# A two-layer decoder on one core: two narrow attentions run as one pipe, q and k made a round earlier, second expert weights loaded in the wide stage

## Chip, cores and metric

The program runs on one core of a Trainium2 chip. The metric is the time on the device in microseconds (us), from launch to the last output; three runs of the kernel before took 1066.50, 1066.52 and 1068.87, so the median is 1066.5. A core has five engines with a queue of instructions each: TensorE (PE; its weight loads are PEld), VectorE (DVE), ScalarE (ACT), GpSimd (POOL) and SyncE (SP, which here only starts transfers). They run on their own and meet at semaphores.

## What is computed

Six residual steps on `x` of 16 batches by 128 tokens by 128 features, each on a layer-normalised input:

```python
x = x + L0_attn(ln(x))          # one head, scores times the cosine of another score
x = x + L0_xattn(ln(x), ctx)    # 16 heads of 8: "cross attention", X0 below
x = x + L0_ffn(ln(x))           # 16 heads of 8, causal (C0 below), then 8 experts, top 2
x = x + L1_attn(ln(x))          # 16 heads of 8, linear attention
x = x + L1_xattn(ln(x), ctx)    # 16 heads of 64: "wide" below
x = x + L1_ffn(ln(x))           # 8 experts, top 2
```

The two steps that the change touches most:

```python
# X0: q from x, k and v from ctx; token i sees keys up to i
scores = einsum('bhqd,bhkd->bhqk', q @ Wq.T, k @ Wk.T) / sqrt(8) * log(16)
scores = scores - max(scores)                  # the max is taken before the mask
num = exp(where(future, -inf, scores)); attn = num / (sum(num) + 1)
out = (attn @ v) @ Wo.T

# C0, the attention inside L0_ffn: z is x normalised a second time, times ln1_w plus ln1_b
q, k, v = split(z @ Wqkv + bqkv)
attn = softmax(where(causal, q k^T / sqrt(8), min))
u = x + (attn @ v) @ Wo + bo                   # then layer norm and experts
```

## The kernel before

Each step is a stage; all five engines go through the stages in the same order, and a stage starts on an engine when the stage before is complete (`after_previous`). One batch fills the 128 partitions. Stages X0 and C0 have one function per engine (`pe_narrow`, `act_narrow`, `pool_narrow`, `dve_narrow`, and `sp_narrow` for the context loads), called once with `X0` and once with `C0`. Each runs `iteration(i, par)` for rounds i = -3 to 16. Some rounds are written out, rounds 3 to 12 stand in a hardware loop of pairs (`skewed`). The order of work is written by hand in the order of the `if there(...)` blocks of a round; waits name how many batches a semaphore must have counted. A round works on several batches at once. In round i:

- TensorE: scores of batch i+1 (L792, four groups of 4 heads, each on 32 of the 128 rows of the array; in C0 then the causal mask, added as a matmul with the identity, L797), transposes of probabilities of batch i (L820, 4 times 4 heads), output projection of i-1 (L825; in C0 its bias as a matmul of one row, L827), values times probabilities (L838), projections of i+2 (L846 k, L847 q, L848 v; in C0 the bias of v as one row, L850), heads turned back (L856), transposes of context and normalised tokens of i+3 (L866, L867).
- VectorE: denominators and `merged` of i-1 (L1021 to L1029), statistics of i+3 (L1035, L1038), the two halves of the softmax of i+1: peak (L1003) and subtraction (L1007), 8 heads each; the residual add of i-1 (L1056 in X0, L1058 in C0), the normalisation of i+3 (L1012). In C0 the second statistics of i+3 stand between the halves.
- ScalarE: copies of turned probabilities `probsT` (L887), exponentials of the first half (L880), `headsT` (L905), k, q and values of i+2 (L912 to L921), exponentials of the second half (L880 again), `both` of i+3 (L929 in X0, L931 in C0).
- GpSimd: reciprocal roots (L963 to L971), in X0 zeroing of the future in each half of the probabilities (L955), and `wide` of i+2 (L980): k repeated for four heads and masked, from which TensorE makes the scores of i+2 in the next round.

PSUM has eight banks: scores in 0 to 3, turned probabilities in 4 and 5, heads and `both` in 6, projections in 5, output in 7. After C0 come the experts (M0; 39 blocks of 128 tokens), linear attention, the wide attention, the experts again (M1). The weights of M1 overwrite those of M0 in `wall`: `sp_second_wall` (L1763 to L1766) sends 17 transfers as soon as the last block of M0 has its output. In linear attention GpSimd gathers the expert outputs of each batch with indirect transfers (L1194) and VectorE adds them to x (L1224).

## Time and profile before

| | |
|---|---|
| median of 3 runs | 1066.5 us |
| profiled execution, its span | 1076.0, 1074.3 us |
| busy share of the span: PE, PEld, DVE, ACT, POOL | 75%, 61%, 62%, 48%, 39% |
| stretch 96 to 245 us (X0): busy PE, DVE, ACT, POOL | 111.1, 104.6, 93.7, 64.9 us |
| stretch 257.9 to 404.8 us (rounds of C0): the same | 122.4, 101.1, 87.6, 37.8 us |
| stretch 552 to 634 us (linear attention): the same | 47.4, 51.0, 27.9, 46.0 us |
| wide stage: transposes of batches 1, 2, 3 on PE at | 644.3, 654.7, 668.1 us |

"Busy" is the time in which an engine worked on any instruction; matmuls are pipelined, so a busy TensorE is not one at its peak. The granted clock is the share of full speed (2.4 GHz) that TensorE was given; it has two levels, 1.2 and 2.4 GHz. A row that says `[0.81 <-POOL wide L980]` means: the engine was idle for 0.81 us before this instruction, and GpSimd's instruction of line 980 that writes `wide` let it go.

### The profile page before, as it was taken

Reading aid. Unit: us, or ns where it says so; the run is one execution under the profiler, and the core shown is the slowest. Engines: PE = TensorE matmul, PEld = TensorE weight load, DVE = VectorE, ACT = ScalarE, POOL = GpSimd, SP = SyncE. Lnnn points to the kernel's source line nnn. Section 1 sums busy time; section 2 is a strip of 40 time slices with the busy share of each in tenths; the row PEclk is TensorE's granted clock in tenths of the full one; section 3 lists DMA queues with packets and bytes.
Section 4 is the critical chain, followed back from the end, with each engine's and each line's share of the span. In section 5 each row is a group of like instructions: output and inputs, shape, how many; then the busy total and the mean of one; then the engine's idle time right before and its main releaser. Section 6 shows DMA issues by size and latency. Waiting matters only on the chain.

```text
span 1074.3 us, 20742 instructions
## 1 busy us (share of the span) xinstructions
PE 805.7 (75%) x6625; PEld 657.8 (61%) x6625; DVE 663.7 (62%) x1648; ACT 520.7 (48%) x1219; POOL 414.4 (39%) x519
## 2 busy tenths in 40 slices
PE   4756787875888887589946669999999994667740
PEld 3544455552555556478833458989998983566640
DVE  3855787754676675666636747666667666744434
ACT  2432677662665564335524436655665651233433
POOL 3241445432222211085226713233323230587753
PEclk9986899996999998689977989999999995699985
DMA  7400000000000001022252100000000001011132
GB/s 212 142 1 10 9 8 8 6 1 1 2 1 0 0 1 40 1 60 65 53 180 57 30 13 9 4 7 5 5 2 5 0 12 29 26 41 43 43 79 65
DMA packets 45678, 34.26 MB, mean 32 GB/s; under 512 B 5362, under 2 KB 40890, under 8 KB 45612
## 3 DMA queue, kind: packets, MB, share of 16 engines
q1 hardware_dynamic: 40268, 23.85, 7.7%
q0 software_dynamic: 4768, 9.32, 3.5%
q8 instruction: 35, 0.57, 0.2%
q10 hardware_dynamic: 576, 0.26, 0.1%
q14 instruction: 31, 0.25, 0.1%
HBM read 25.61 MB, written 8.26 MB: 32 GB/s over the span
## 4 chain that ended last, share of the span: by engine, by line
PE 49%; DVE 15%; issue 11%; POOL 11%; ACT 7%; DMA 4%; DVEq 1%; POOLq 0%; SPq 0%; ACTq 0%
PE bank L1381 6%; PE bank L1342 5%; PE bank L820 5%; PE bank L792 4%; PE bank L1715 3%; ACT probsT L887 3%; PE bank L1367 3%; PE bank L1398 3%; POOL xb L1846 3%; PE bank L1724 2%; PE bank L1354 2%; POOL wide L980 2%; POOL yo L1852 2%; DMA xb<-xn,row_from 2%; PE bank L838 2%
## 5 line engine op out<-in xcount | busy, mean ns | idle before, releaser
L1803 ACT ACTIVATE hidden<-bank,wring 128x128 f32<-128x128 f32 x312 | 89.0, 368 | 146.4 <-PE bank L1715 146.4
L1500 POOL TENSOR_TENSOR probs<-probs,den 128x512 f32<-128x512 f32 x64 | 65.8, 1040 | 161.9 <-DVE den L1537 161.9
L1846 POOL DMA_INDIRECT xb<-xn,row_from x78 | 84.0, 1078 | 93.8 <-DVE row_from L2026 56.1
L887 ACT ACTIVATE probsT<-bank 128x512 f32<-128x512 f32 x128 | 76.5, 599 | 76.9 <-PE bank L820 73.3
L1003 DVE TENSOR_REDUCE peak<-bank 128x8 f32<-128x1024 f32 x64 | 78.0, 1219 | 54.9 <-PE bank L797 35.2
L2044 DVE COPY wring<-wall 128x1156 f32 x78 | 67.1, 861 | 59.8 <-DVE ys L2061 52.6
L1715 PE MATMUL bank<-xT,wring 128*128 128x128 f32 x624 | 91.2, 291 | 6.5 <-DVE xT L2051 4.0
L1715 PEld LDWEIGHTS bank<-xT,wring 128*128 128x128 f32 x624 | 79.6, 200 | 14.6 <-DVE xT L2051 10.2
L1724 PE MATMUL bank<-wring,hidden 128*128 128x128 f32 x624 | 84.2, 279 | 0.7 <-ACT hidden L1803 0.7
L820 PE MATMUL bank<-ident,probs 128*128 128x128 f32 x512 | 76.1, 285 | 9.1 <-ACT probsT L887 9.1
L1007 DVE TENSOR_TENSOR probs<-bank,peak 128x1024 f32<-128x1024 f32 x64 | 78.3, 1224 | 6.1
L1724 PEld LDWEIGHTS bank<-wring,hidden 128*128 128x128 f32 x624 | 77.6, 196 | 1.1 <-ACT hidden L1803 1.1
L880 ACT ACTIVATE probs<-probs 128x1024 f32<-128x1024 f32 x64 | 67.7, 1057 | 13.4 <-DVE probs L1007 13.4
L820 PEld LDWEIGHTS bank<-ident,probs 128*128 128x128 f32 x512 | 57.7, 145 | 26.1 <-ACT probsT L887 16.7
L1535 DVE TENSOR_REDUCE den<-probs 128x4 f32<-128x512 f32 x64 | 43.2, 674 | 47.1 <-ACT probs L1425 47.1
L1381 PE MATMUL bank<-bothT,x_m 128*128 128x128 f32 x512 | 65.2, 287 | 0.7 <-ACT bothT L1470 0.7
L1381 PEld LDWEIGHTS bank<-bothT,x_m 128*128 128x128 f32 x512 | 61.9, 198 | 3.8 <-issue 2.4
L792 PE MATMUL bank<-wide,qT 32*128 32x512 f32 x256 | 42.2, 731 | 27.6 <-POOL wide L980 22.1
L955 POOL TENSOR_SCALAR_AFFINE_SELECT probs<-probs 128x1024 f32<-128x1024 f32 x32 | 34.9, 1092 | 67.9 <-ACT probs L880 67.9
L1342 PEld LDWEIGHTS bank<-bothT,wide 128*128 128x128 f32 x512 | 59.7, 192 | 1.3
L1342 PE MATMUL bank<-bothT,wide 128*128 128x128 f32 x512 | 59.7, 275 | 0.0
L1522 DVE TENSOR_REDUCE peak<-bank 128x4 f32<-128x512 f32 x64 | 43.7, 684 | 25.8 <-PE bank L1342 25.8
(323 smaller groups left out, 1814.0 us busy)
## 6 DMA issues: line engine op xcount, KB each, us to landing
wall<-in_L_ffn_fc_w SPq DMA_DIRECT2D x16, 256.0 KB, 5.2
wall<-in_L_ffn_W SPq DMA_DIRECT2D x16, 256.0 KB, 5.9
yo<-ys SPq DMA_DIRECT2D x39, 64.0 KB, 1.5
ctx_rows<-in_ctx SPq DMA_DIRECT2D x32, 64.0 KB, 1.8
xn<-m_normed SPq DMA_DIRECT2D x8, 256.0 KB, 2.3
xb<-xn,row_from POOLq DMA_INDIRECT x78, 2.7
y<-yo SPq DMA_DIRECT2D x4, 256.0 KB, 2.9
tokensT<-yo SPq DMA_DIRECT2D x4, 256.0 KB, 3.4
```

The source lines that it names most:

```text
L792: mm = nc.tensor.matmul(bank[:, g, :], qT[p1][r, :], wide[p1][r, 0:HG, :], start=True, stop=s.cross)
L820: mm = nc.tensor.transpose(quarters(4 + g % 2)[:, j, :], probs[p0][:, HG * g + j, :], ident[:, :])
L880: nc.scalar.activation(pr, pr, ACT.Exp, scale=s.scale).then_inc(s["probs"], 1)
L887: nc.scalar.activation(probsT[:, HG * g:HG * g + HG, :], quarters(4 + g % 2), ACT.Copy).then_inc(s["probsT"], 1)
L1003: nc.vector.tensor_reduce(peak[p1][:, hs], pair, AX.X, ALU.max).then_inc(s["chain"], 1)
L1007: nc.vector.tensor_tensor(probs[p1][:, hs, :], pair, peak[p1][:, hs].unsqueeze(2).to_broadcast([P, 2 * HG, P]), ALU.subtract).then_inc(s[" ...
L1342: mm = nc.tensor.matmul(quarters(g)[:, j, :], wide[p1][:, HG * g + j, :], bothT[p1][:, 1, :], start=True, stop=True)
L1381: mm = nc.tensor.matmul(quarters(4 + g % 2)[:, j, :], x1_m[:, HG * g + j, :], bothT[p0][:, 0, :], start=True, stop=True)
L1715: mm = nc.tensor.matmul(quarters(j % 2)[:, f, :], wring[:, j % WR, f * P:(f + 1) * P], xT[:, j % TR, :], start=True, stop=True)
L1724: mm = nc.tensor.matmul(bank[:, 6 + j % 2, 0:P], hidden[:, j % HR, f, :], wring[:, j % WR, FF + f * P:FF + (f + 1) * P], start=f == 0, sto ...
L1803: ins = nc.scalar.activation(hidden[:, j % HR, f, :], quarters(j % 2)[:, f, :], ACT.Gelu, bias=wring[:, j % WR, 2 * FF + P + f:2 * FF + P ...
L1846: nc.gpsimd.indirect_dma_start(xb[:, j % XR, :], None, xn[s.layer], bass.IndirectOffsetOnAxis(ap=row_from[:, j:j + 1], axis=0)).then_inc(s ...
```

## The change

The two calls become one: each engine runs `iteration(i, par, within)` for i = -4 to 32 over 32 batches, 16 of X0 followed by 16 of C0 (`batch` says which stage and which of its batches a number is, or none). Rounds 3 to 10 and 17 to 26 stand in loops. No engine waits between X0 and C0 except where data are needed.

The projections are split: k and q are made for batch i+3, v for i+2. GpSimd makes `wide` of i+3, which is used two rounds on. `both` is made for i+4 and moves to bank 4, heads turned back to bank 6. The scores are issued in two halves, each after the same half of the batch before is released; in C0 each half has its own mask. The transpose of `merged` moves behind the first pair of probability transposes, and the values' matmuls wait for the copies group by group. ScalarE does the second half's exponentials last. C0's statistics are made for i+5.

The causal attention's two bias matmuls go. The bias of v times Wo is added to `bo` once, in the load stage (as one row that all partitions hold), and GpSimd adds that row to `y` for each C0 batch. The weights of M1 are sent in the wide stage, one expert behind each of the context loads of batches 2 to 9.

```diff
@@ pe_load_rest @@
-            nc.tensor.transpose(bank[:, 7, 0:NCOL], col_rows[:, :], ident[0:NCOL, 0:NCOL]).then_inc(L["rest_ps"], 1)
+            pe.wait_ge(L["vec"], 16 * (len(vec_loads) - N_FIRST))
+            nc.tensor.transpose(bank[:, 7, 0:NCOL], col_rows[:, :], ident[0:NCOL, 0:NCOL])
+            nc.tensor.transpose(bank[:, 7, 2 * P:3 * P], c0_bv[:, :], ident[:, :]).then_inc(L["rest_ps"], 1)
...
+            pe.wait_ge(L["rest_dve"], 9)
+            nc.tensor.matmul(bank[:, 7, 0:P], c0_bv[:, :], c0_o[:, :], start=True, stop=True).then_inc(L["rest_ps"], 1)
@@ dve_load_rest @@
+            dve.wait_ge(L["rest_ps"], 9)
+            nc.vector.tensor_tensor(c0_bo[:, :], bank[:, 7, 0:P], c0_bo[:, :], ALU.add).then_inc(L["rest_dve"], 1)
@@ the order of rounds @@
-        NARROW = (-3, 3, 13, 16)
+        def paired(eng, iteration, between=()):
+            for i in range(-4, 3):
+                iteration(i, i % 2, None)
+            with eng.Fori(0, 4) as pair:
+                iteration(2 * pair + 3, 1, X0)
+                iteration(2 * pair + 4, 0, X0)
+            for i in range(11, 17):
+                iteration(i, i % 2, None)
+            with eng.Fori(0, 5) as pair:
+                iteration(2 * pair + 1, 1, C0)
+                iteration(2 * pair + 2, 0, C0)
+            for i in range(27, 2 * NB + 1):
+                if 2 * NB - i < len(between):
+                    between[i - 2 * NB - 1]()
+                iteration(i, i % 2, None)
@@ pe_narrow @@
+                def scores(half):
+                    s, b = batch(i + 1, within)
...
+                    if since(s, b, 1):
+                        pe.wait_ge(s["shifted"], 2 * (b - 1) + half + 1 + s.past["shifted"])
+                    for g in (2 * half, 2 * half + 1):
                         r = slice(32 * g, 32 * g + 32)
                         mm = nc.tensor.matmul(bank[:, g, :], qT[p1][r, :], wide[p1][r, 0:HG, :], start=True, stop=s.cross)
                     if not s.cross:
-                        for g in range(G):
+                        for g in (2 * half, 2 * half + 1):
                             mm = nc.tensor.matmul(bank[:, g, :], ident16[:, :], future[:, :, :], start=False, stop=True)
...
-                    if not s.cross:
-                        mm = nc.tensor.matmul(bank[:, 7, P:2 * P], ones_row[:, :], c0_bo[0:1, :], start=False, stop=True)
...
+                    for g in range(G):
+                        pe.wait_ge(s["probsT"], G * b + g + 1 + s.past["probsT"])
+                        for h in range(HG * g, HG * g + HG):
...
+                s, b = batch(i + 3, within)
+                if s:
+                    pe.wait_ge(s["both"], b + 1 + s.past["both"])
...
+                    nc.tensor.matmul(bank[:, 5, P:2 * P], s.wk, bothT[p1][:, s.kv, :], start=True, stop=True)
+                    nc.tensor.matmul(bank[:, 5, 0:P], s.wq, bothT[p1][:, 0, :], start=True, stop=True).then_inc(s["qk_ps"], 1)
@@ pool_narrow @@
-                if there(i + 2):
-                    b = i + 2
+                s, b = batch(i + 3, within)
+                if s:
                     pool.wait_ge(s["k"], b + 1 + s.past["k"])
...
+                s, b = batch(i + 4, within, C0)
+                if s:
+                    pool.wait_ge(s["normed"], b + 1 + s.past["normed"])
+                    take(pool, L["passed"])
+                    nc.gpsimd.tensor_tensor(y[:, b, :], y[:, b, :], c0_bo[:, :], ALU.add).then_inc(s["cleared"], 1)
@@ sp_wide @@
+            load(0, 0)
+            load(1, 1)
+            sp.wait_ge(M0["y_out"], BLOCKS)
+            for b in range(2, NB):
+                load(b, b % 2)
+                if 2 <= b < 2 + E:
+                    second_wall(b - 2)
```

TensorE in a written-out round of C0, before (`wide`, `qT`: masked keys and queries; `future`: the mask):

```order
L792 MATMUL bank<-wide,qT 128x512 x4
L797 MATMUL bank<-future,ident 128x512 x4
L805 MATMUL bank<-ident,merged 128x128
L820 MATMUL bank<-ident,probs 128x128 x16
L825 MATMUL bank<-c_o,mergedT 128x128
L827 MATMUL bank<-c_bo,ones_row 128x128
L838 MATMUL bank<-probsT,values 32x128 x16
L846 MATMUL bank<-bothT,c_qkv 128x128
L847 MATMUL bank<-bothT,c_qkv 128x128
L848 MATMUL bank<-c_qkv,bothT 128x128
L850 MATMUL bank<-c_bv,ones_row 128x128
L856 MATMUL bank<-ident,headsT 128x128 x4
```

The same place now (L834 scores, L837 mask, L857 probabilities, L882 values, L897 output, L903 values' projection, L910 and on k and q):

```order
L834 MATMUL bank<-wide,qT 128x512 x2
L837 MATMUL bank<-future,ident 128x512 x2
L834 MATMUL bank<-wide,qT 128x512 x2
L837 MATMUL bank<-future,ident 128x512 x2
L857 MATMUL bank<-ident,probs 128x128 x8
L869 MATMUL bank<-ident,merged 128x128
L857 MATMUL bank<-ident,probs 128x128 x8
L882 MATMUL bank<-probsT,values 32x128 x16
L893 MATMUL bank<-ident,normed 128x128
L897 MATMUL bank<-c_o,mergedT 128x128
L903 MATMUL bank<-c_qkv,bothT 128x128
L910 MATMUL bank<-bothT,c_qkv 128x128
```

The scores and masks now alternate by halves, the two matmuls of one row are gone, and the transpose of the normalised tokens stands ahead of the projections.

VectorE at the end of X0 before: the last three batches drain, then C0's first statistics begin.

```order
L1003 TENSOR_REDUCE peak<-bank 128x8
L1007 TENSOR_TENSOR probs<-bank,peak 128x1024
L1056 TENSOR_TENSOR x<-bank,x 128x128
L1021 TENSOR_SCALAR den<-bank 128x16
L1024 RECIPROCAL den<-den 128x16
L1029 TENSOR_TENSOR merged<-bank,den 128x128
L1056 TENSOR_TENSOR x<-bank,x 128x128
L1035 BN_STATS stats<-x 128x6
L1038 BN_AGGR moments<-stats 128x2
L1012 TENSOR_SCALAR y<-x,moments,rstd 128x128
L1047 BN_STATS stats<-y 128x6
L1050 BN_AGGR moments<-stats 128x2
```

Now, five rounds before X0's last add (L1096 denominators, L1084 statistics, L1071 and L1075 softmax, L1080 normalisation):

```order
L1096 TENSOR_SCALAR den<-bank 128x16
L1099 RECIPROCAL den<-den 128x16
L1104 TENSOR_TENSOR merged<-bank,den 128x128
L1084 BN_STATS stats<-x 128x6
L1087 BN_AGGR moments<-stats 128x2
L1084 BN_STATS stats<-x 128x6
L1087 BN_AGGR moments<-stats 128x2
L1071 TENSOR_REDUCE peak<-bank 128x8
L1075 TENSOR_TENSOR probs<-bank,peak 128x1024
L1080 TENSOR_SCALAR normed<-x,moments,rstd 128x128
L1080 TENSOR_SCALAR y<-x,moments,rstd 128x128
L1084 BN_STATS stats<-y 128x6
```

C0's statistics of its first batch now stand in the same round as those of X0's last.

## Rows read from the trace of the kernel before

**Rows 1.** Part 5 of the page: the score matmuls. Busy, mean ns | idle before, releaser.
```profile
L792 PE MATMUL bank<-wide,qT 32*128 32x512 f32 x256 | 42.2, 731 | 27.6 <-POOL wide L980 22.1
```

**Rows 2.** VectorE in order of time: start us, us, operation [idle before, releaser].
```profile
105.29 1.22 DVE L1003 TENSOR_REDUCE peak<-bank 128x8 f32<-128x1024 f32 x1 [4.10 <-PE bank L792]
...
110.08 1.15 DVE L1012 TENSOR_SCALAR normed<-x,moments,rstd 128x128 f32<-128x128 f32 x1
...
163.88 1.22 DVE L1003 TENSOR_REDUCE peak<-bank 128x8 f32<-128x1024 f32 x1 [0.90 <-PE bank L792]
...
169.73 0.17 DVE L1021 TENSOR_SCALAR den<-bank 128x16 f32<-128x16 f32 x1 [0.26 <-PE bank L856]
...
172.02 1.23 DVE L1003 TENSOR_REDUCE peak<-bank 128x8 f32<-128x1024 f32 x1 [0.88 <-PE bank L792]
...
228.99 1.23 DVE L1003 TENSOR_REDUCE peak<-bank 128x8 f32<-128x1024 f32 x1 [1.37 <-PE bank L792]
...
256.63 1.23 DVE L1003 TENSOR_REDUCE peak<-bank 128x8 f32<-128x1024 f32 x1 [3.61 <-PE bank L797]
...
335.65 1.22 DVE L1003 TENSOR_REDUCE peak<-bank 128x8 f32<-128x1024 f32 x1 [1.83 <-PE bank L797]
...
345.45 1.22 DVE L1003 TENSOR_REDUCE peak<-bank 128x8 f32<-128x1024 f32 x1 [1.84 <-PE bank L797]
...
404.80 1.22 DVE L1003 TENSOR_REDUCE peak<-bank 128x8 f32<-128x1024 f32 x1 [2.13 <-PE bank L797]
```

**Rows 3.** Busy us of PE, PEld, DVE, ACT, POOL; clock, DMA: the hole.
```profile
228.99:256.63 27.64, 15.87 (x134) 10.13 (x135) 10.59 (x27) 9.96 (x20) 7.28 (x14) 0.77 0.00 1
```

**Rows 4.** TensorE in order of time, one X0 round.
```profile
165.23 1.31 PE L820 MATMUL bank<-ident,probs 128*128 128x128 f32 x8 [0.25 <-ACT probsT L887]
...
167.23 1.08 PE L838 MATMUL bank<-probsT,values 128*32 128x128 f32 x32 [0.46 <-ACT probsT L887]
...
168.24 0.49 PE L846 MATMUL bank<-bothT,turned 128*128 128x128 f32 x2
...
169.60 0.33 PE L866 MATMUL bank<-ident,ctx_rows 128*128 128x128 f32 x1
...
170.85 1.14 PE L792 MATMUL bank<-wide,qT 32*128 32x512 f32 x8 [0.81 <-POOL wide L980]
```

**Rows 5.** ScalarE and GpSimd in order of time, the same X0 round.
```profile
169.22 0.28 ACT L912 ACTIVATE kT<-bank 128x128 f32<-128x128 f32 x1 [0.24 <-PE bank L848]
...
169.70 1.07 ACT L880 ACTIVATE probs<-probs 128x1024 f32<-128x1024 f32 x1
...
170.65 0.39 ACT L929 ACTIVATE bothT<-bank 128x256 f32<-128x256 f32 x1
...
170.94 1.09 POOL L955 TENSOR_SCALAR_AFFINE_SELECT probs<-probs 128x1024 f32<-128x1024 f32 x1 [0.32 <-ACT probs L880]
```

**Rows 6.** TensorE in order of time, one C0 round and a later one.
```profile
333.93 1.14 PE L792 MATMUL bank<-wide,qT 32*128 32x512 f32 x8 [1.23 <-POOL wide L980]
...
335.00 1.04 PE L797 MATMUL bank<-future,ident 128*128 128x512 bf16 x4
...
337.35 1.31 PE L820 MATMUL bank<-ident,probs 128*128 128x128 f32 x8 [0.33 <-ACT probsT L887]
...
338.82 0.48 PE L827 MATMUL bank<-c_bo,ones_row 1*128 1x128 f32 x2
...
343.73 1.14 PE L792 MATMUL bank<-wide,qT 32*128 32x512 f32 x8 [1.03 <-POOL wide L980]
...
353.38 2.09 PE L792 MATMUL bank<-wide,qT 32*128 32x512 f32 x8 [0.98 <-POOL wide L980]
```

**Rows 7.** Start of linear attention: VectorE, GpSimd, DMA landing (us, 560 to 800).
```profile
559.03 0.35 DVE L1224 SCALAR_TENSOR_TENSOR x<-y,gate_col,x 128x128 f32<-128x128 f32 x1 [10.12 <-DMA tokensT<-yo,slot_whole]
...
552.61 0.94 POOL L1194 DMA_INDIRECT tokensT<-yo,slot_whole  x1 [0.30 <-issue]
...
tokensT<-yo,slot_whole POOLq DMA_INDIRECT x14, 2.6
```

More of the change, by code:

```diff
@@ L800, in iteration, with turn, by @@
-                if there(i - 1):
-                    b = i - 1
+                    mm.then_inc(s["score_ps"], 1)
+                def turn(g):
+                    s, b = batch(i, within)
+                    if not s:
+                        return
+                    if g % 2 == 0:
+                        pe.wait_ge(s["ready"], 2 * b + g // 2 + 1 + s.past["ready"])
+                    def by(n):
+                        return min(b + n + s.past["both"], 2 * NB) if isinstance(b, int) else b + n + s.past["both"]
+                    if g >= 2:
+                        pe.wait_ge(s["probsT"], G * b + g - 1 + s.past["probsT"])
+                    elif g == 1:
+                        pe.wait_ge(s["values"], by(2))
+                    else:
+                        pe.wait_ge(s["both"], by(4))
+                    for j in range(HG):
+                        mm = nc.tensor.transpose(quarters(4 + g % 2)[:, j, :], probs[p0][:, HG * g + j, :], ident[:, :])
+                    mm.then_inc(s["turn_ps"], 1)
@@ L950, in select @@
                 def select(half):
-                    if s.cross and there(i + 1):
-                        pool.wait_ge(s["probs"], 2 * (i + 1) + half + 1 + s.past["probs"])
+                    s, b = batch(i + 1, within, X0)
+                    if s:
+                        pool.wait_ge(s["probs"], 2 * b + half + 1 + s.past["probs"])
                         pr = probs[p1][:, 2 * HG * half:2 * HG * half + 2 * HG, :]
@@ L1011, in normalise @@
-                def normalise(mom, r, src, dst):
-                    return nc.vector.tensor_scalar(dst, src, mom[:, p1, 0:1], r[:, p1, :], ALU.subtract, ALU.mult)
-                if there(i - 1):
-                    b = i - 1
-                    norm_chain.begin(b)
+                    s, b = batch(i + 1, within)
+                    if not s:
+                        return
+                    if half == 0:
+                        soft_chain[s].begin(b)
+                    hs = slice(2 * HG * half, 2 * HG * half + 2 * HG)
@@ L1031, in iteration @@
                                             ALU.mult).then_inc(s["merged"], 1)
[L1032 to L1038 removed]
+                s, b = batch(i + 4, within, C0)
@@ L1039, in iteration @@
+                if s:
+                    stat_chain[s].begin(b)
+                    dve.wait_ge(X0["done"], b + 1 + X0.past["done"])
+                    moments_of(s, p1, stats, moments, x[:, b, :], "stat")
                 soften(0)
-                if not s.cross and there(i + 3):
-                    b = i + 3
+                s, b = batch(i + 4, within, X0)
+                if s:
+                    if since(s, b, 2):
+                        dve.wait_ge(s["both_ps"], b - 1 + s.past["both_ps"])
```

420 lines of the change are left out of this document (200 added, 220 removed).

## The prediction

> **What bounds the kernel now.** I read the page first. No engine is full over the whole span, so the sum of busy times decides nothing, and the change has to be priced stage by stage. The row of the score matmuls on the page shows the first lead: TensorE stands idle 27.6 us ahead of them, 22.1 of it until GpSimd has made the masked keys `wide` [rows 1]. Next I read VectorE in order of time, because its two-pass softmax (peak, then subtract) runs once per half batch and its first `peak` marks each round. Cross attention (X0) has its first at 105.29 and its last at 228.99: 15 intervals in 123.70 us, 8.25 each. Causal attention (C0) has them at 256.63 and 404.80: 148.17 us, 9.88 each. Between the two stands a hole of 27.64 us [rows 2], in which the granted TensorE clock is 0.77 of full [rows 3].
>
> Inside an X0 round (163.88 to 172.02, 8.14 us) VectorE waits 0.26 for the heads turned back and 0.88 for scores [rows 2], so it works or hands over to itself for 7.0 us. TensorE waits 0.25 and 0.46 for copies of probabilities and 0.81 for `wide` [rows 4]: 6.6 us of work. In a C0 round (333.93 to 343.73, 9.80 us) TensorE waits only 0.33 and 1.03 [rows 6], so it has 8.44 of work, while VectorE, from 335.65 to 345.45 with one wait of 1.84 [rows 2], has 7.96. The wait for `wide` closes a ring in both: projection of k on TensorE, copy on ScalarE (169.22), masking on GpSimd, scores of the very next round. X0 is thus nearly VectorE's, C0 TensorE's, and both pay this ring.
>
> **The change, part by part.** *q and k a round further ahead.* `wide` is made one round earlier than it is used, so it has a whole round of slack, and 0.81 to 1.03 of TensorE's idle goes. What is late next must be looked for. In X0 three candidates come out. VectorE: 7.0. TensorE: 6.6. And a new ring, because the second half's exponentials now stand last in ScalarE's round, behind the copy of `both`: after the values' matmuls come two transposes (169.60 and 0.43 on), the output projection (0.3, my estimate from the 0.48 of two matmuls of the same width in [rows 6]) and the projections (0.98 from 168.24 to the copy at 169.22, [rows 4, 5]); then copies and exponentials, which end at 170.77 now, 1.55 after 169.22, plus 0.35 for `both` ahead of them; then 0.17 and 1.09 for GpSimd's select [rows 5], 0.1 to TensorE, 2.00 from the second pair of probability transposes to the start of the values' matmuls (165.23 to 167.23) and a quarter of their 1.08 [rows 4]. Sum: 0.43 + 0.3 + 0.98 + 1.55 + 0.35 + 0.17 + 1.09 + 0.1 + 2.00 + 0.27 = 7.24. Longest of the three, so 7.2 against 8.14, 0.95 less. Over 15 intervals: 14.2. Bounds: 7.0 (VectorE alone) and 7.7 (ring plus one lost hand-over of about half a microsecond, like the 0.46): 17.1 and 6.6.
>
> *C0's round.* From 9.80 go 1.03 (the wait for `wide`) and the two bias matmuls of one row, 0.48 each [rows 6]; the next group starts slightly before they end, so I count 0.41 each, 0.8. The values' matmuls now wait group by group for the copies rather than for the last one: 0.4, from the 0.46 of X0 [rows 4]. Against this, the scores are now issued as two row groups, their mask, two row groups, their mask. Eight score matmuls, four heads' groups at once, take 1.07 in all now (333.93 to 335.00) [rows 6], though one of them is on average 0.731 long [rows 1]: the four row groups run beside each other. Each half alone therefore takes the same 1.07, and the mask between them uses all rows and cannot run beside either. So + 1.07. In X0 no mask stands between the halves, and by the times above the second half's bank is free (VectorE finishes the batch before about 0.3 ahead), so there I count nothing. C0: 9.80 - 1.03 - 0.8 - 0.4 + 1.07 = 8.6, above VectorE's 7.96, 1.2 less than before; over 15 intervals 18.0, and 0.8 in the drain. The bounds are 7.96 (the split costs nothing: 27.6) and 9.3 (no gain in the values' matmuls, 0.3 more in waits: 7.5).
>
> The Trainium skill speaks against this part: "TensorEngine Tiling (Array Packing)", section "Tiling Modes", says that different tiles load and multiply in parallel, and that changing the tiling mode drains the engine. The first half agrees with the 1.07 for four groups; the second would put a drain at each of three more mode changes in a C0 round, for which the page gives no figure. The row at 335.00 starts before the 1.14 of 333.93 is over, so here the change of mode shows no cost of its own; by the rule the round would lie above 8.6, by the row at 8.6.
>
> *One pipe.* VectorE normalises C0's first batches, and ScalarE and GpSimd prepare them, during X0's last rounds. The hole of 27.64 becomes one round that carries both preparations; I take 8.1, between an X0 and a C0 round: 19.5 less. The work that hides the preparation is X0's own last five rounds, in which VectorE has 7.0 of at least 7.2; only one round holds both (0.9 of statistics more). Bounds: 20.5 and 17.
>
> *GpSimd adds the bias row to y* once per C0 batch, at the end of its round, and VectorE's last add of the batch, four rounds later, waits for it: hidden, 0, as GpSimd is busy for 37.8 of 146.9 us of C0's rounds (the table of busy times). No row shows that operation at this size; at worst it lengthens a VectorE pass that collides with it. A normalisation of 0.35 took 1.15 once beside GpSimd's select and masking [rows 2], so the upper bound is 0.8 a round, 12 us in all; that row is one of 32 and I keep it as part of the slow case. The skill's "SBUF — State Buffer" (its single rule on contention) calls the shared port pair an exclusive lock, the loser waiting for the whole instruction. By it I would add up to one GpSimd pass per C0 round where they meet; they meet only if the normalisation of y stands beside it, and that one is what GpSimd waits for, so the sum is the same.
>
> *Second expert weights in the wide stage.* Before, 16 loads of 256 KB and the bias go out at 549.3, just as linear attention gathers its inputs. VectorE's first add waits 10.12 us, to 559.03; the gather that it waits for was issued at 552.61, and such gathers land 2.6 after issue in the stretch from 560 on [rows 7]. Alone it would land at 555.2: 3.8 less, and about 0.2 in the next batches: 4.0. Bounds 1 and 5. In the wide stage the queue must not hold up the context loads behind 512 KB; each load there is sent more than a round ahead of its use, and a round is over 10 us (644.3 to 654.7 in the table), so 0.
>
> *What it costs.* X0's fill has one stage more: two more transposes and the second projection stand ahead of the first scores, at half clock some 1.1. The load stage transposes and multiplies the value bias, some 0.6 on VectorE's and TensorE's hand-overs. Bounds of both together: 0.5 and 3.
>
> Sum: 14.2 + 19.5 + 18.0 + 0.8 + 4.0 - 1.7 = 54.8 us. The profiled execution took 1076.0 (span 1074.3 and 1.7 around it) and would take 1021.2; the median of the timed runs, 1066.5, lies 9.5 below it, and the same 54.8 from it gives 1011.7.
>
> **Rivals.** (a) *C0 becomes VectorE's.* If the split halves overlap with something after all, C0 runs at 7.96, 9.6 us better: 1002. For it: VectorE's idle is the smaller one in every view. Against: four groups in 1.07. (b) *The hand-overs decide.* ScalarE's round in the new order has exponentials behind four copies; with X0 at 7.8 and C0 at 9.3 the sum is 6.8 + 19.5 + 7.5 + 0.8 + 4.0 - 1.7 = 36.9, 1030. For it: all three X0 candidates lie within 0.6, and rings that close tie. (c) *Slower than before: the clock.* At half clock the score matmuls take 2.09 rather than 1.14 [rows 6]. Were the denser pipe granted half clock, a C0 round would go to about 15 and an X0 round to 12, six more than forecast in each. It decides from nine such rounds of 31 (54.8 / 6); all of them would give about 1190. Against: the low clock in this trace is found with idle (0.77 in the hole), and the pipe has less of it. (d) *The weights only move their collision:* then 4.0 is lost, 1016, inside my own range. That the pipe is really one, and the weights really in the wide stage, the order of instructions shows.
>
> **How the numbers follow.** My forecast (1011.7, its own range 1003 to 1020, (d) within it) has 0.58, (a) 0.20, (b) 0.19, (c) 0.03. The predicted time is 1011.7. All low bounds at once give 71 us less (996), all high ones 29 (1037); they will not all meet, so the range is 998 to 1031. A change within 0.3% (3.2 us), which is about what these runs can tell from none, would need (c) to land there: 0.01. Faster 0.97, slower 0.02.
>
> **What would show it.** Right: first `peak` of X0 to last in some 108 to 110 us, no hole after it, C0's 15 intervals in 130, TensorE starting scores without a wait for `wide`, S of each half 1.07 long in C0, VectorE's first add of linear attention some 6 us after its last one of the experts. A C0 round under 8.2 speaks for (a), one of 9 or more with idle ahead of probability copies for (b). A hole that stays, a granted clock of 0.5 inside steady rounds, or context loads that land late in the wide stage would make the prediction wrong.

## The result and the profile after

The timed runs of the changed kernel gave 1009.4 us (median of 4; 1008.2 to 1010.7), those of the kernel before beside them 1067.7 (1066.5 to 1071.3). The ratio is 0.9449 with a 95% interval of 0.942 to 0.9478, so the change saves 5.5%, between 56 and 62 us. The forecast was 1011.7. A later set of six runs gave 1009.3 again, with 1072.2 for the kernel before beside it (ratio 0.9427). The profiled execution took 1010.4 with a span of 1008.6.

Part 5 of the page after: the score matmuls, VectorE's `peak`, and the transposes of probabilities (busy us, mean ns | idle before, releaser).

```profile
L1071 DVE TENSOR_REDUCE peak<-bank 128x8 f32<-128x1024 f32 x64 | 77.8, 1215 | 7.8 <-PE bank L834 4.7
L857 PE MATMUL bank<-ident,probs 128*128 128x128 f32 x512 | 70.0, 280 | 10.6 <-ACT probsT L940 7.1
L834 PE MATMUL bank<-wide,qT 32*128 32x512 f32 x256 | 60.5, 670 | 0.4 <-DVE probs L1075 0.2
```

The 27.6 us that TensorE idled ahead of the scores [rows 1] are 0.4, and `wide` is named no more. VectorE's `peak` in order of time (start, us, operation [idle before, releaser]); these answer to [rows 2]:

```profile
108.25 1.23 DVE L1071 TENSOR_REDUCE peak<-bank 128x8 f32<-128x1024 f32 x1 [3.55 <-PE bank L834]
...
213.99 1.19 DVE L1071 TENSOR_REDUCE peak<-bank 128x8 f32<-128x1024 f32 x1
...
221.43 1.19 DVE L1071 TENSOR_REDUCE peak<-bank 128x8 f32<-128x1024 f32 x1
...
345.19 1.22 DVE L1071 TENSOR_REDUCE peak<-bank 128x8 f32<-128x1024 f32 x1 [0.66 <-PE bank L837]
```

The 15 intervals of X0 fell from 123.7 to 105.7 us, the hole from 27.6 to 7.4, the 15 intervals of C0 from 148.2 to 123.8. Only the first `peak` is later (105.29 before). The windows of the former hole, of C0, and of the experts behind it (length, busy us of PE, PEld, DVE, ACT, POOL, granted clock, DMA share, GB/s), to be held against [rows 3]:

```profile
213.99:221.43 7.44, 7.21 (x71) 4.26 (x69) 6.87 (x16) 5.97 (x12) 4.84 (x9) 1.00 0.00 0
221.43:345.19 123.76, 120.24 (x1104) 72.99 (x1102) 103.81 (x186) 86.60 (x176) 41.43 (x78) 1.00 0.00 1
345.19:489.44 144.25, 119.92 (x943) 106.37 (x943) 89.73 (x241) 66.40 (x193) 49.69 (x47) 0.88 0.17 43
```

The one round that replaces the hole has TensorE busy for 7.21 of 7.44 us at full clock, and in all of C0 TensorE is busy for 97% of the time. Before, C0 ran at 0.95:

```profile
256.63:404.80 148.17, 123.66 (x1108) 80.13 (x1107) 102.33 (x192) 87.64 (x172) 37.83 (x70) 0.95 0.00 1
```

TensorE through one C0 round after (answers to [rows 6]):

```profile
285.38 1.13 PE L834 MATMUL bank<-wide,qT 32*128 32x512 f32 x4
286.44 0.60 PE L837 MATMUL bank<-future,ident 128*128 128x512 bf16 x2
286.98 1.13 PE L834 MATMUL bank<-wide,qT 32*128 32x512 f32 x4
288.04 0.61 PE L837 MATMUL bank<-future,ident 128*128 128x512 bf16 x2
288.48 1.04 PE L857 MATMUL bank<-ident,probs 128*128 128x128 f32 x8
289.36 0.27 PE L869 MATMUL bank<-ident,merged 128*128 128x128 f32 x1
289.85 1.14 PE L857 MATMUL bank<-ident,probs 128*128 128x128 f32 x8 [0.22 <-ACT probsT L940]
290.92 1.18 PE L882 MATMUL bank<-probsT,values 128*32 128x128 f32 x32
292.04 0.33 PE L893 MATMUL bank<-ident,normed 128*128 128x128 f32 x1
292.20 0.39 PE L897 MATMUL bank<-c_o,mergedT 128*128 128x128 f32 x2
...
293.70 1.13 PE L834 MATMUL bank<-wide,qT 32*128 32x512 f32 x4
```

A round is 8.32 us (285.38 to 293.70) and holds one wait of 0.22. Each half of the scores takes 1.06 by starts (285.38 to 286.44, 286.98 to 288.04), as long as all four groups together took before. In X0, where the same two halves are issued with no mask between them, all eight matmuls together take 1.09 (155.19 to 156.28):

```profile
155.19 1.16 PE L834 MATMUL bank<-wide,qT 32*128 32x512 f32 x8
156.28 1.09 PE L857 MATMUL bank<-ident,probs 128*128 128x128 f32 x8
```

So it is the mask between the halves, and not the issue in two parts, that makes each half cost the whole.

In linear attention the first add of VectorE waits 6.28 rather than 10.12 us [rows 7]:

```profile
496.01 0.35 DVE L1298 SCALAR_TENSOR_TENSOR x<-y,gate_col,x 128x128 f32<-128x128 f32 x1 [6.28 <-DMA tokensT<-yo,slot_whole]
```

### The profile page after: what moved, and what is told of

Read it like the earlier page. It is cut to its first block, busy times and chain, and to the rows that moved or that the text cites. A ratio compares the mean times of both kernels' runs of the same rounds, so it can differ in the third digit from the quotient of the medians.

```text
span 1008.6 us, 20690 instructions
## 1 busy us (share of the span) xinstructions
PE 793.1 (79%) x6564; PEld 643.7 (64%) x6564; DVE 662.6 (66%) x1650; ACT 514.8 (51%) x1219; POOL 420.4 (42%) x535
## 4 chain that ended last, share of the span: by engine, by line
PE 56%; DVE 15%; issue 9%; POOL 7%; ACT 5%; DMA 5%; DVEq 1%; SPq 0%; POOLq 0%; ACTq 0%
PE bank L1462 6%; PE bank L1423 5%; PE bank L834 5%; PE bank L857 5%; PE bank L1796 4%; PE bank L882 3%; PE bank L1448 3%; DMA xb<-xn,row_from 3%; PE bank L1805 3%; PE bank L1479 3%; PE bank L1435 3%; POOL xb L1919 2%; PE bank L837 2%; POOL yo L1925 2%; DVE lane_hot L2091 2%
## 5 line engine op out<-in xcount | busy, mean ns | idle before, releaser
L940 ACT ACTIVATE probsT<-bank 128x512 f32<-128x512 f32 x128 | 69.7, 595 | 49.5 <-PE bank L857 48.3
L1071 DVE TENSOR_REDUCE peak<-bank 128x8 f32<-128x1024 f32 x64 | 77.8, 1215 | 7.8 <-PE bank L834 4.7
L1075 DVE TENSOR_TENSOR probs<-bank,peak 128x1024 f32<-128x1024 f32 x64 | 78.3, 1224 | 5.7
L857 PE MATMUL bank<-ident,probs 128*128 128x128 f32 x512 | 70.0, 280 | 10.6 <-ACT probsT L940 7.1
L857 PEld LDWEIGHTS bank<-ident,probs 128*128 128x128 f32 x512 | 56.7, 142 | 33.7 <-issue 12.0
L834 PE MATMUL bank<-wide,qT 32*128 32x512 f32 x256 | 60.5, 670 | 0.4 <-DVE probs L1075 0.2
L1506 ACT ACTIVATE probs<-probs 128x512 f32<-128x512 f32 x64 | 40.0, 626 | 29.7 <-DVE probs L1607 29.7
```

Of the source, the lines that this page charges most:

```text
L834: mm = nc.tensor.matmul(bank[:, g, :], qT[p1][r, :], wide[p1][r, 0:HG, :], start=True, stop=s.cross)
L857: mm = nc.tensor.transpose(quarters(4 + g % 2)[:, j, :], probs[p0][:, HG * g + j, :], ident[:, :])
L940: nc.scalar.activation(probsT[:, HG * g:HG * g + HG, :], quarters(4 + g % 2), ACT.Copy).then_inc(s["probsT"], 1)
L1071: nc.vector.tensor_reduce(peak[p1][:, hs], pair, AX.X, ALU.max).then_inc(s["chain"], 1)
L1075: nc.vector.tensor_tensor(probs[p1][:, hs, :], pair, peak[p1][:, hs].unsqueeze(2).to_broadcast([P, 2 * HG, P]), ALU.subtract).then_inc(s[" ...
```

## The experiments

Each kernel was timed beside the kernel before, whose median was 1072.2 us beside "changed, again" and e1 to e3, 1069.5 beside e4 to e7, and 1069.9 beside e8 to e11; the ratios are to these medians. A difference of up to some 3 us between kernels that were not timed together can therefore come from the measurement, and the stages decide. The stages of each profiled execution, in us, are differences between starts of VectorE's rows: X0 and C0 from first to last `peak` (15 intervals), "hole" between them, "experts" from C0's last `peak` to the last weighted output, "gather" from there to the first add of linear attention. "start" is the time of X0's first `peak`, counted from the first instruction.

| kernel | timed median | start | X0 | hole | C0 | experts | gather |
|---|---|---|---|---|---|---|---|
| before | 1067.7 | 105.3 | 123.7 | 27.6 | 148.2 | 143.8 | 10.4 |
| changed | 1009.4 | 108.3 | 105.7 | 7.4 | 123.8 | 144.2 | 6.6 |
| changed, again | 1009.3 | 107.1 | 105.6 | 7.4 | 123.7 | 142.1 | 6.8 |
| e1 scores together | 996.5 | 106.6 | 105.7 | 7.7 | 115.7 | 137.6 | 6.6 |
| e2 ring back | 1065.4 | 106.4 | 118.6 | 8.4 | 159.1 | 138.5 | 7.0 |
| e3 two pipes | 1030.4 | 109.5 | 102.2 | 32.5 | 122.4 | 143.6 | 6.6 |
| e4 weights back | 1017.5 | 110.1 | 105.6 | 7.4 | 123.8 | 144.2 | 10.8 |
| e5 one wait for values | 1026.3 | 108.2 | 113.2 | 7.4 | 133.0 | 142.6 | 6.6 |
| e6 fill | 1010.0 | 105.7 | 107.4 | 7.4 | 123.7 | 143.5 | 6.5 |
| e7 bias by matmul | 1013.3 | 110.8 | 105.7 | 7.4 | 129.7 | 140.5 | 6.5 |
| e8 e1 and fewer statistics | 986.4 | 108.3 | 103.3 | 7.1 | 107.9 | 137.8 | 6.7 |
| e9 e8 and denominators | 987.6 | 108.9 | 103.2 | 7.3 | 107.9 | 137.8 | 6.6 |
| e10 changed and fewer statistics | 1005.6 | 108.4 | 103.5 | 6.8 | 124.5 | 138.3 | 6.6 |
| e11 before, weights moved | 1066.5 | 103.3 | 122.8 | 27.7 | 146.9 | 142.0 | 6.5 |

**The changed kernel again** (no edit).

> The changed kernel once more, as the base for the experiments beside it: 1009.4, ratio 0.945. C0's 15 intervals again 123 to 125 us, the hole one round. If C0's round differed by more than 0.1 us from the 8.25 of the first profile, differences of 4 us between the experiments would mean nothing.

Measured: 1009.3, ratio 0.9427 (0.9395 to 0.9459). C0 is 0.04 us from the first profile. Between these two traces X0 and C0 agree within 0.2 us; over all kernels of the table the start varies by 4 and the experts by up to 7 without being edited, so verdicts below rest on the stage that an edit touches. The kernel before is less steady: in e11, whose X0 and C0 are unchanged, they are 0.9 and 1.3 us shorter.

**e1: scores of C0 issued together.**

```diff
-                        pe.wait_ge(s["shifted"], 2 * (b - 1) + half + 1 + s.past["shifted"])
-                    for g in (2 * half, 2 * half + 1):
+                        pe.wait_ge(s["shifted"], 2 * (b - 1) + (half if s.cross else 1) + 1 + s.past["shifted"])
+                    for g in (2 * half, 2 * half + 1) if s.cross else range(0 if half else G):
```

All scores of C0 now wait until both halves of the batch before are released.

> C0's four score groups are issued together again, then the masks half by half. Theory T (TensorE binds C0, and splitting costs 1.07 a round, as the forecast had it): TensorE's round falls by 1.07, C0's round from 8.25 to VectorE's 7.96, 15 x 0.29 = 4.4 us faster, 1005. Theory V (rival a: VectorE binds C0 already): within 1.5 us of the changed kernel, though TensorE then stands idle for about 1 us a round. Theory N (splitting costs TensorE nothing): the busy time of TensorE a round stays the same, and no time changes.

Measured: 996.5, ratio 0.9303 (0.9274 to 0.9332), 12.8 less. TensorE, then VectorE, in C0:

```profile
280.95 1.14 PE L834 MATMUL bank<-wide,qT 32*128 32x512 f32 x8 [0.73 <-DVE probs L1075]
282.02 1.04 PE L837 MATMUL bank<-future,ident 128*128 128x512 bf16 x4
282.89 1.04 PE L857 MATMUL bank<-ident,probs 128*128 128x128 f32 x8
...
288.82 1.14 PE L834 MATMUL bank<-wide,qT 32*128 32x512 f32 x8 [0.64 <-DVE probs L1075]
```

```profile
282.66 1.22 DVE L1071 TENSOR_REDUCE peak<-bank 128x8 f32<-128x1024 f32 x1
...
290.54 1.22 DVE L1071 TENSOR_REDUCE peak<-bank 128x8 f32<-128x1024 f32 x1
```

TensorE's busy time over C0's 15 intervals falls from 120.2 to 104.5 us, 1.05 a round, as theory T said and theory N did not. TensorE now idles 0.64 to 0.73 a round for VectorE's subtraction, and VectorE's round is 7.88: theory T in its mechanism, at nearly twice its size. The gain in C0 is 8.0 us rather than 4.4, because the looped rounds had been 8.32, not 8.25, and because the last three rounds, in which VectorE has no statistics, fall to 7.15 each (8.30 before the edit). Another 4.5 of the 12.8 lie in the experts, which the edit doesn't touch (see the last section).

**e2: k, q and `wide` one round ahead only.**

```diff
-                s, b = batch(i + 3, within)
+                s, b = batch(i + 2, within)
```

in three places: TensorE's projections (L905), ScalarE's copies (L960), GpSimd's masking (L1036), with the other buffer of each pair.

> k, q and `wide` are made for batch i+2 again and used in the next round; all else as changed. Theory D (the distance is what took 0.81 and 1.03 of wait out of each round): X0's round goes from 7.05 to about 7.9 and C0's from 8.25 to about 9.2, with TensorE waiting for `wide`: 15 x 0.85 + 15 x 0.95 = 27 us slower, 1036. Theory O (the other moves of the order did it, and the distance is only slack): rounds grow by under 0.2, at most 6 us slower; the shorter fill gives about 2 back.

Measured: 1065.4 (1053.2 to 1072.1), ratio 0.9905 (0.987 to 0.994): 56 slower, twice what theory D said. TensorE's scores, and windows of two neighbouring rounds:

```profile
284.23 1.13 PE L834 MATMUL bank<-wide,qT 32*128 32x512 f32 x4 [1.44 <-POOL wide L1040]
285.82 1.97 PE L834 MATMUL bank<-wide,qT 32*128 32x512 f32 x4
296.71 1.13 PE L834 MATMUL bank<-wide,qT 32*128 32x512 f32 x4 [1.51 <-POOL wide L1040]
...
306.53 1.13 PE L834 MATMUL bank<-wide,qT 32*128 32x512 f32 x4 [1.44 <-POOL wide L1040]
```

```profile
286.00:298.00 12.00, 10.49 (x74) 6.79 (x73) 7.30 (x13) 6.08 (x12) 2.90 (x6) 0.72 0.00 0
```

X0 does what was expected: 118.6 against 105.6, 0.87 a round. In C0 the wait is 1.44, and a round without a fall of the clock is 9.8 (296.71 to 306.53); but a round with one is 12.5 (284.23 to 296.71), and there are several: of C0's 159.1 us, 34 are at half clock, against none in the changed kernel. In the trace C0 is 35.4 us longer and X0 13.0. Why the wait is 1.44 and not the 1.03 of the kernel before no run tells. The profiled execution was the shortest of the ten (1053.2). I take the longer ones to have more such rounds; only the one trace is there, so that is argued, not shown.

**e3: two pipes.** The rounds -4 to 16 run with X0's batches alone, then 11 to 32 with C0's alone:

```diff
             for i in range(11, 17):
-                iteration(i, i % 2, None)
+                iteration(i, i % 2, "x")
+            for i in range(11, 17):
+                iteration(i, i % 2, "c")
```

> X0's rounds are run to their end and then C0's from their fill on, each round as in the changed kernel, so nothing of C0 is prepared in X0. Theory H (the hole is worth its length): a hole of 27 to 31 us comes back in place of 7.4, 20 to 23 us slower, 1030 to 1032, and X0's and C0's steady rounds stay at 7.05 and 8.25. Theory S (part of it is given back, as X0's last rounds now carry C0's preparation and the clock falls elsewhere): X0's last rounds get shorter by 0.4 each and only 14 to 17 us come back, 1024 to 1026.

Measured: 1030.4, ratio 0.9606 (0.9577 to 0.9634), 21.1 slower: theory H in its total. The window is the stretch between the last `peak` of X0 (211.70) and C0's first (244.19):

```profile
211.00:244.00 33.00, 17.68 (x142) 10.99 (x136) 15.12 (x40) 10.96 (x24) 12.80 (x24) 0.70 0.00 1
```

The hole is 32.5, five more than before's (I put that to the fill, which has one stage more), 20 of it at half clock. Against its 25.0, X0's last four rounds give 3.5 back (6.3 to 6.8 us without C0's preparation, 7.4 to 7.7 with it) and C0's first round 1.1 (6.5 against 7.7), which theory S had named for X0, but with 14 to 17 in all.

**e4: weights sent early again.**

```diff
+            sp.wait_ge(M0["y_out"], BLOCKS)
+            for e in range(E):
+                second_wall(e)
             load(0, 0)
             load(1, 1)
```

> The changed kernel with the second expert weights sent again as soon as the experts' outputs are away, ahead of the wide stage's context loads. Theory K (the gather collides with them): VectorE's first add of linear attention waits about 10 us again instead of 6.3, 3.8 to 4.0 slower, 1013. Theory M (moving them only moved the collision): the wide stage, freed of them, gives 2 to 4 back, and the total is within 1.5 us.

Measured: 1017.5, ratio 0.9511 (0.9491 to 0.9531). VectorE's first add of linear attention:

```profile
501.84 0.35 DVE L1298 SCALAR_TENSOR_TENSOR x<-y,gate_col,x 128x128 f32<-128x128 f32 x1 [10.46 <-DMA tokensT<-yo,slot_whole]
```

The wait is 4.2 longer (10.46 against 6.28): theory K. The rounds of linear attention behind it take 1.3 more (63.6 against 62.3), but that is not the weights: they take 62.5 in the kernel before, where the weights are sent early too, 61.9 in the second trace of the changed kernel, and 63.0 in e11. The wide stage is the same to 0.1 us (226.2), so nothing moved there. That the timed median is 8 us longer and not 4 is start and experts (3.0 and 2.1 longer in this trace than in "changed, again"), which the edit doesn't touch.

**e5: the values' matmuls wait once, for the last copy.**

```diff
+                    pe.wait_ge(s["probsT"], G * b + G + s.past["probsT"])
                     for g in range(G):
-                        pe.wait_ge(s["probsT"], G * b + g + 1 + s.past["probsT"])
```

> The values' matmuls wait for the last of the four copies of probabilities again, in both stages. By the forecast's term (0.4 a round, in C0 alone, X0 being VectorE's) 6 us slower, 1015. By the rows of the changed kernel they start at 290.92 while the last copy ends at 291.63, so 0.7 a round in C0 is 11 us and some 0.3 in X0 4 more: 1020 to 1024. If the copies are no wait at all, 0.

Measured: 1026.3, ratio 0.9586 (0.9567 to 0.9605). TensorE in C0, in order of time:

```profile
286.59 1.08 PE L882 MATMUL bank<-probsT,values 128*32 128x128 f32 x32 [0.69 <-ACT probsT L940]
```

The single wait costs 0.62 a round in C0 (9.3 us) and 0.50 in X0 (7.6 us), 17 us in all and more than either estimate. The forecast had counted 0.4 in C0; in X0 it had the group by group wait inside the sum of its ring, as a quarter of the values' 1.08.

**e6: GpSimd's root ahead of `wide` in the fill.**

```diff
+                first = isinstance(i, int) and i < 0
+                if first:
+                    widen(i + 2, p0)
                 select(0)
...
+                if not first:
+                    widen(i + 3, p1)
```

> Only the first four rounds differ: GpSimd makes the reciprocal root of the next batch ahead of `wide`, so that VectorE's third normalisation need not wait 3.45 us (97.5, 99.5, 103.8 are the first three now). If that wait is what the fill costs, the first `peak` comes 2.0 to 2.8 us earlier, 1006.8. If the half clock of the fill and TensorE's own order set it, under 0.7 us.

Measured: 1010.0, ratio 0.945 (0.943 to 0.947): nothing that shows, as the second case had it. The third normalisation no longer waits 3.45 us, and from the first one to the first `peak` it is 8.8 instead of 10.8 us. But the clock comes back when it did. VectorE's `peak` in the first rounds (115.21 is a second half's), and windows of the fill (columns as above):

```profile
105.74 1.22 DVE L1080 TENSOR_REDUCE peak<-bank 128x8 f32<-128x1024 f32 x1 [3.86 <-PE bank L834]
...
112.55 1.22 DVE L1080 TENSOR_REDUCE peak<-bank 128x8 f32<-128x1024 f32 x1 [1.16 <-PE bank L834]
115.21 1.22 DVE L1080 TENSOR_REDUCE peak<-bank 128x8 f32<-128x1024 f32 x1
121.77 1.23 DVE L1080 TENSOR_REDUCE peak<-bank 128x8 f32<-128x1024 f32 x1 [0.98 <-PE bank L834]
```

```profile
97.00:107.00 10.00, 6.16 (x24) 3.73 (x24) 3.36 (x11) 2.00 (x8) 4.44 (x8) 0.50 0.10 26
107.00:117.00 10.00, 8.47 (x48) 6.15 (x52) 8.60 (x11) 4.99 (x10) 2.96 (x4) 0.53 0.03 8
```

The half-clock stretch ends at 116.4 here and at 116.9 in the changed kernel. The second interval is 9.2 us (112.55 to 121.77) instead of 7.6, and from the first normalisation to X0's last `peak` it is 116.2 instead of 116.5: by these rows the work moved forward falls into the half-clock stretch and loses there nearly all that it had won.

**e7: the output bias by a matmul of one row,** and no add on GpSimd.

```diff
-                    nc.gpsimd.tensor_tensor(y[:, b, :], y[:, b, :], c0_bo[:, :], ALU.add).then_inc(s["cleared"], 1)
+                        mm = nc.tensor.matmul(bank[:, 7, P:2 * P], ones_row[:, :], c0_bo[0:1, :], start=False, stop=True)
```

> C0's output bias (with the bias of v folded in) is added by a matmul of one row again and GpSimd's add to y goes. By the forecast's price of such a matmul, 0.4 in a round that TensorE sets: 6 us slower, 1015. By the starts of the rows of before (338.82 to 339.43, and the matmuls behind a one-row one start 0.09 later than now) 0.7: 10 us, 1020. If VectorE sets C0's round (rival a) 0 to 1. If GpSimd's add on y had cost VectorE something through their common memory port, up to 3 us less than each of these.

Measured: 1013.3, ratio 0.9473 (0.946 to 0.9486); C0 is 5.9 us longer, 0.40 a round (the timed median only 4.0, with experts 1.6 shorter). That is the forecast's price of 0.4, and shows again that TensorE sets C0.

**e10: fewer statistics on VectorE, scores still split.** The second normalisation in C0 takes its root from the first one's variance and is applied to `x`:

```diff
-                    moments_of(s, p1, stats2, moments2, y[:, b, :], "stat2")
...
+                    nc.gpsimd.tensor_scalar(var_eps2[:, p1, :], moments[:, p1, 1:2], 1.0 + EPS, EPS * EPS, ALU.mult,
+                                            ALU.add).then_inc(s["pool_chain"], 1)
```

> The changed kernel with scores split as they are, and only the statistics of y taken from VectorE as in e8_stats. Theory T (TensorE sets C0's rounds of the changed kernel at 8.25): C0 gains under 0.15 a round, 0 to 2 us, and the last four rounds of X0 0.4 to 0.7 each, 2 to 3 us: 1005 to 1008. Theory V (rival a: VectorE sets them): C0's round 7.6, 10 us faster, 999.

Measured: 1005.6, ratio 0.9406 (0.9386 to 0.9426). VectorE, C0:

```profile
283.41 0.26 DVE L1103 RECIPROCAL den<-bank 128x16 f32<-128x16 f32 x1 [0.78 <-PE bank L917]
...
291.83 0.26 DVE L1103 RECIPROCAL den<-bank 128x16 f32<-128x16 f32 x1 [0.78 <-PE bank L917]
```

C0 stays (124.5 against 123.8): what VectorE no longer does, it now waits, 0.78 a round, for the heads. X0's last rounds gain 2.1 and the round between the stages 0.7. The timed median fell by 3.7 all the same and so inside the 1005 to 1008 of theory T, but the experts, which the edit doesn't touch, are 3.8 shorter in this trace; the hit of the total is luck, the stage is what counts. Rival (a) is out for the changed kernel.

**e8: the edits of e1 and e10 together.**

> The kernel of e1_scores_together, and C0's second normalisation is worked out from the first one's moments (mean 0, reciprocal root of v(1+eps)+eps^2 applied to x itself), so that VectorE's statistics of y go: from the end of y to the second `peak` it spends 1.02 us in e1's rows (285.17 to 286.19), about 0.75 of them on these. Theory V (with the scores together VectorE sets C0's rounds and the last ones of X0): 16 rounds 0.72 shorter, C0's round from 7.87 to about 7.15, where TensorE's own work (8.32 less 1.17) stands too: 10 to 11.5 us faster than e1, 986. Theory T (TensorE and its hand-overs still set them): under 2 us, 995 to 997.

Measured: 986.4 (985.6 to 990.4), ratio 0.9231 (0.9208 to 0.9255), the fastest with e9: 23 us below the changed kernel and 10.1 below e1, which was timed in another set (by the ratios it is 7.7). By the stages C0 is 7.8 shorter than in e1, X0 2.4 and the round between them 0.7, 10.8 in all, as theory V said. C0's 15 intervals take 107.9, 7.2 each. TensorE, C0, starts the scores without a wait, and by VectorE's rows there is none ahead of `peak` either:

```profile
274.69 1.14 PE L835 MATMUL bank<-wide,qT 32*128 32x512 f32 x8
275.76 1.04 PE L838 MATMUL bank<-future,ident 128*128 128x512 bf16 x4
...
281.86 0.71 PE L835 MATMUL bank<-wide,qT 32*128 32x512 f32 x4
```

**e9: e8, and the 1 of X0's denominators added in ScalarE's copy.**

```diff
-                    nc.scalar.activation(headsT[p0][:, :, :], quarters(6), ACT.Copy).then_inc(s["headsT"], 1)
+                    kind = dict(func=ACT.Identity, bias=den_one[:, 0:1]) if s.cross else dict(func=ACT.Copy)
+                    nc.scalar.activation(headsT[p0][:, :, :], quarters(6), **kind).then_inc(s["headsT"], 1)
```

> As e8_stats, and in X0 the 1 is added to the denominators in ScalarE's copy of the heads (a column of ones in the rows of the denominators), so VectorE loses an operation of 0.17 and a hand-over, 0.21 to 0.33 a round. Theory V (VectorE alone sets X0's rounds of 7.05 or 6.86 in the loop): 15 x 0.2 to 0.3 = 3 to 5 us faster than e8. Theory R (a ring through ScalarE or GpSimd stands right behind, as the forecast's 7.24 had it): under 1 us.

Measured: 987.6, ratio 0.9227 (0.9203 to 0.925), the same as e8; X0 103.2 against 103.3: VectorE alone does not set X0's rounds, theory R. TensorE in two X0 rounds:

```profile
151.95 1.09 PE L862 MATMUL bank<-ident,probs 128*128 128x128 f32 x8 [0.47 <-POOL probs L1026]
...
158.80 1.09 PE L862 MATMUL bank<-ident,probs 128*128 128x128 f32 x8 [0.64 <-ACT probsT L945]
```

By these rows the ring through the second half's exponentials and GpSimd's select stands right behind VectorE, at 6.85 (151.95 to 158.80). The select ends at 158.67 and ScalarE's copies of the first pair, which the second row names, at 158.73, so two chains tie there; no run separates them.

**e11: the kernel before with nothing but the weights moved** (its loads are sent from the wide stage's queue, as in the change).

```diff
-            sp_second_wall(sp)
```

> The kernel before, with nothing changed but the place of the second expert weights (in the wide stage, as in the changed kernel). VectorE's first add of linear attention waits 6.3 rather than 10.1 us; 4.0 faster, ratio 0.9963 (forecast, bounds 1 and 5). If the collision only moves (rival d), 1.000. The two measured terms of e4_weights_back, 4.0 at the gather and 1.3 in the rounds behind it, would give 5.3, ratio 0.995.

Measured: 1066.5 against 1069.9, ratio 0.9972 (0.9956 to 0.9989), 1.2 to 4.7 us faster; the gather stretch is 6.5 against 10.4 in the traces. That agrees with the forecast's 0.9963; the 0.995, which counted the 1.3 of e4's rounds, lies outside the interval.

## Why the forecast held, step by step

The direction, the likeliest case (TensorE sets C0, everything else hidden) and the time were right; 1009.4 stands against 1011.7. Several terms were off, and most of them on the same side, so that the last 2 us of agreement are luck, as the sum below shows.

- *X0's rounds, 14.2 forecast, 18.0 measured* (7.05 a round, 6.86 in the loop). The step was right that something stands right beside VectorE, as e9 shows; that it is the new ring is read from e9's rows. Its sum was too long: 6.85, not 7.24. By these rows the longest misses were the transposes and the output projection (0.5 in place of 0.73) and the stretch from the second pair of probability transposes to the end of the values' matmuls (2.18 in place of 2.27). VectorE's own 7.0 had counted hand-overs that are shorter now. Waiting for the copies group by group, which the ring's sum had as a quarter of 1.08 in place of the whole, is worth 0.5 a round there by e5.
- *The hole, 19.5 forecast, 20.2 measured* in the trace, and 21.1 in the timed runs of e3, whose own hole is five longer than before's, so that the two agree only in part by the same cause. The preparation that it moves is not quite free: X0's last rounds take 7.4 to 7.7 rather than 6.3 to 6.8. The step's "only one round holds both" was wrong, four more do; rounds shorter than forecast covered it.
- *C0's rounds, 18.0 forecast, 24.4 measured.* The forecast put a round at 8.6 from 9.80; it was 8.25 on the mean, from 9.88. 15 times 0.08 is 1.2 us: two of the rounds before were 11.2 and 11.0 long, at half clock for 3.4 us each, and I had taken an ordinary one. Of the other 5.2, the step "values' matmuls group by group" was mis-sized, 0.62 by e5 and not 0.4, which is 3.3. The output bias was right (0.40, e7; that of v was not tried alone), the wait for `wide` too (it is gone), and the split costs what was said, 1.06 by the rows and a little more through the masks (0.98 for the two pairs by the starts above, 0.87 for four together in e1, 282.02 to 282.89). The last 1.9 are unexplained; I suspect the order of the small matmuls behind the values, and no run tells.
- *The drain, 0.8 forecast:* nothing. From C0's last `peak` to the last residual add it was 16.4 (404.80 to 421.17) and is 16.5 (345.19 to 361.65).
- *GpSimd's add on y, 0 forecast:* 0. It takes 0.46 and nobody waits for it.
- *Weights, 4.0 forecast:* 3.8 at the gather, 4.2 by e4, 1.2 to 4.7 in all by e11.
- *Costs, 1.7 forecast:* the fill step failed. From the first normalisation to the first `peak` it was 7.0 (98.31 to 105.29) and is 10.8 (97.49 to 108.25), 3.8 rather than 1.1; half of it (2.0 by e6) is a root that stands behind `wide` in GpSimd's queue, which the step had not looked at. By e6 taking that half away gains nearly nothing in time, so what the fill really costs is open. What the load stage costs can't be told, as the start varies by 4 us between kernels.

The sum of 54.8 came out at 57 to 58 in the first timed runs (62.8 against the kernel before beside the second set). The two traces differ by more, 65.7, as the profiled execution of before was 9.5 above its median. Read as the forecast of a trace, the same sum gave 1021.2, and 1010.4 came: 10.8 too slow. With e11's trace for X0 and C0 before, X0 gains 17.1, the hole 20.2 and C0 23.1, against 51.7 forecast for the three. So these three were some 9 us too small in all. The drain that isn't there and the longer fill take some 3 of it back; that 1009.4 still came within 2.3 of the forecast is chance, for the median of the kernel before alone goes from 1066.5 to 1072.2 from one set of runs to the next.

Of the rivals, (a) is refuted by e10 and e7: taking work from VectorE alone gives C0 nothing, adding it to TensorE costs 0.40 a round. (b) did not happen, but by e9's rows its hand-overs stand right behind VectorE in X0. (c) did not happen to the changed kernel; e2 shows half clock in steady rounds, with waits on TensorE and not with density. (d) is refuted by e4's wide stage. The change would have been best without its split of C0's scores: e1 is 12.8 us faster, 8.0 of them in C0.

The section "Tiling Modes" of the page "TensorEngine Tiling (Array Packing)" of the Trainium skill says that different tiles work in parallel and that changing the mode drains the engine. The first half agrees: two row groups take the same 1.06 as four. For the second the trace has at most the 0.11 that the masks take longer in two parts, and it doesn't say what they are. The prediction had counted three more changes of mode a round; scores, mask, scores, mask in place of scores, mask are two more.

## What to carry to other kernels

Matmuls on separate row groups should be issued with nothing on all rows between them: with the mask between, each half took 1.06 (C0), without it both together 1.09 (X0), and e1 took the 1.05 a round back. When two engines nearly tie, test by taking work from each alone and from both: e1 gave 8.0, e10 nothing, and both together 15.8 in C0. A short wait of TensorE in every round can cost more than its length, since with it the clock may fall; price a ring that closes with the slow rounds that its trace shows, and not with an ordinary one.

## What the runs showed of the hardware

Waits and clock: the changed C0 has TensorE busy for 97% and no half clock in 124 us; with a wait of 1.44 a round (e2) 34 of 159 us are at half clock, and a round goes from 9.8 to 12.5. Waits of 0.43 to 0.83 in every round of the loops (e1 ahead of the scores, e5 ahead of the values) came with no half clock in C0; the kernel before, with 1.0 to 1.2 ahead of the scores in the rounds shown, has two such rounds with 3.4 us of it each.

The experts' stage is the same code in all kernels and took 142 to 144 us in eight of them, 137.6 to 138.5 in five (e7 lies between, at 140.5). The clock tells them apart: over the stage it is 0.88 to 0.89 in the eight, 0.93 in the five, 0.91 in e7. Changed kernel again, then e1, the stage and its first 41 us:

```profile
343.84:486.00 142.16, 119.99 (x943) 106.24 (x943) 88.08 (x242) 66.40 (x193) 50.42 (x47) 0.88 0.18 44
343.84:385.00 41.16, 33.91 (x248) 28.06 (x248) 24.25 (x87) 21.09 (x37) 3.19 (x4) 0.75 0.09 26
```

```profile
335.71:473.30 137.59, 112.41 (x939) 99.86 (x937) 89.19 (x241) 65.81 (x193) 50.12 (x48) 0.93 0.18 46
335.71:376.80 41.09, 27.30 (x268) 22.14 (x266) 30.62 (x113) 21.34 (x37) 3.61 (x5) 0.89 0.09 27
```

So some 5 us can come or go in a stage that an edit doesn't touch. Why the clock falls at its start in some kernels and hardly in others stays open.

VectorE beside GpSimd: in C0's loop the normalisation of y takes 0.54 to 0.67 in nine rounds of ten, the one in X0 0.34 to 0.35. VectorE and GpSimd, the same stretch of the changed kernel:

```profile
286.06 0.54 DVE L1080 TENSOR_SCALAR normed<-y,moments,rstd 128x128 f32 x1
294.40 0.65 DVE L1080 TENSOR_SCALAR normed<-y,moments,rstd 128x128 f32 x1
```

```profile
285.47 1.04 POOL L1041 TENSOR_TENSOR wide<-kT,slot_of 128x512 f32<-128x512 f32 x1 [1.95 <-ACT kT L969]
293.93 1.04 POOL L1041 TENSOR_TENSOR wide<-kT,slot_of 128x512 f32<-128x512 f32 x1 [2.16 <-ACT kT L969]
```

Both end 0.08 to 0.09 after `wide` does (286.60 and 286.51, 295.05 and 294.97). The single rule of "SBUF — State Buffer" in the Trainium skill, an exclusive lock held to the end of an instruction, agrees with that, though the loser does not pay its whole length behind it: 0.34 long by itself, it ends 0.08 to 0.09 after. The forecast had looked for this meeting at the wrong instruction: it is `wide`, not the add on y, that stands beside the normalisation. It costs 0.2 to 0.3 a round, which TensorE's longer round hides.
